# Routing weights of two mixtures of experts: 13 of 16 TensorE products replaced by DMA broadcasts

## The diff under test

Thirteen of the sixteen weight products go: those of the blocks 2 to 7 of the first mixture's experts, and of the experts 1 to 7 of the second. In their place ScalarE copies the turned weights from PSUM to a buffer in SBUF (32 rows of 512), SyncE stores the experts' rows in DRAM, waits for that, and reads each row back broadcast over 64 or 128 partitions, into one of three free buffers (`Q`, `O`, `xnT`) in turn; a buffer is filled again when VectorE has used it. VectorE's multiplication waits for the arrival and takes its second operand from that buffer in SBUF instead of PSUM. The first products stay: two blocks in the first mixture, one expert in the second. SyncE does the first mixture's transfers ahead of the load of part 12, and the second's ahead of the output.

```diff
--- before.py
+++ after.py
@@ -48,6 +48,7 @@
 SPLITS = ((1, 1, 1, 1, 1, 2, 1, 0), (1, 1, 1, 1, 1, 1, 0, 0))
 M0_BLOCKS = L0_E * L0_F // P
 M1_PER = L1_F // P
+M0_SPREAD, M1_SPREAD = 2, 1
 
 
 def blocks_of(n):
@@ -941,6 +942,44 @@
                           ALU.subtract).then_inc(self.c_lo, 1)
 
 
+class SentWeights:
+
+
+
+    def __init__(self, core, n, E, first, plain, slots, of):
+
+        self.core, self.n, self.E, self.first, self.plain, self.slots, self.of = core, n, E, first, plain, slots, of
+        self.scratch = core.nc.dram_tensor(f"comb_scratch{n}", (E, N), F32, kind="Internal").ap()
+        self.plain_ready, self.stored = core.sem("comb_plain"), core.sem("comb_stored")
+        self.arrived = [core.sem(f"weights_arrived{i}") for i in range(len(slots))]
+
+    def scalar(self, act):
+
+        act.activation(self.plain[64:96, :], self.core.bank67[64:96, 1, :], ACT.Copy).then_inc(self.plain_ready, 1)
+
+    def slot(self, s):
+        return self.slots[(self.first + s) % len(self.slots)]
+
+    def counted(self, s):
+
+        return 16 * sum(len(self.of[i]) if i >= 0 else 2 for i in range(s, -self.first - 1, -len(self.slots)))
+
+    def sync(self, sp, slot_free):
+        sp.wait_ge(self.plain_ready, self.n + 1)
+        sp.dma_start(self.scratch, self.plain[64:64 + self.E, :]).then_inc(self.stored, 16)
+        sp.wait_ge(self.stored, 16 * (self.n + 1))
+        for s, experts in enumerate(self.of):
+            if s >= len(self.slots):
+                slot_free(sp, s - len(self.slots))
+            r = P // len(experts)
+            for i, e in enumerate(experts):
+                sp.dma_start(self.slot(s)[r * i:r * i + r, :], self.scratch[e:e + 1, :].broadcast_to([r, N]))\
+                  .then_inc(self.arrived[(self.first + s) % len(self.slots)], 16)
+
+    def wait(self, eng, s):
+        eng.wait_ge(self.arrived[(self.first + s) % len(self.slots)], self.counted(s))
+
+
 class Halves:
 
 
@@ -959,18 +998,20 @@
 
 
     def __init__(self, core, n, f0, d0, w0, blocks, X, combT=None, router=None, out_scale=1.0, natural=1, natural_ready=None,
-                 apart=0, apart_to=None, fillers=2):
+                 apart=0, apart_to=None, fillers=2, sent=None, sent_at=None):
 
 
 
         self.apart, self.apart_to, self.fillers = apart, apart_to, fillers
+
+        self.sent, self.sent_at = sent, [None] * len(blocks) if sent_at is None else sent_at
         self.core, self.n, self.f0, self.blocks, self.X, self.combT = core, n, f0, blocks, X, combT
         self.router, self.out_scale, self.d0 = router, out_scale, d0
         self.F = len(blocks)
         self.halved = self.F - natural
         self.natural_ready = natural_ready
 
-        self.makers = [f for f in range(self.F) if blocks[f]["spread"] is not None
+        self.makers = [f for f in range(self.F) if blocks[f]["spread"] is not None and self.sent_at[f] is None
                        and (f == 0 or blocks[f]["spread"] is not blocks[f - 1]["spread"])]
         self.made = [w0 + sum(m <= f for m in self.makers) for f in range(self.F)]
         if n == 0:
@@ -1099,6 +1140,8 @@
                 self.router.scalar_turned(act)
             if 0 < f <= self.halved:
                 high(f - 1)
+            if f == 1 and self.sent is not None:
+                self.sent.scalar(act)
             if self.apart and f == self.apart + 2:
                 act.wait_ge(self.down_done, self.d0 + self.apart)
                 act.activation(b["y"][:, :], c.bank67[:, 0, :], ACT.Copy).then_inc(self.apart_ready, 1)
@@ -1156,9 +1199,18 @@
             if plain:
                 dve.sem_inc(self.h_ready, 1)
             else:
-                dve.wait_ge(self.w_done, self.made[f])
-                dve.tensor_tensor(b["h"][0:r, i, :], b["hm"][0:r, i, :], c.bank45[0:r, 0, :], ALU.mult)\
+                if self.sent_at[f] is None:
+                    dve.wait_ge(self.w_done, self.made[f])
+                    weights = c.bank45[0:r, 0, :]
+                else:
+                    self.sent.wait(dve, self.sent_at[f])
+                    weights = self.sent.slot(self.sent_at[f])[0:r, :]
+                dve.tensor_tensor(b["h"][0:r, i, :], b["hm"][0:r, i, :], weights, ALU.mult)\
                    .then_inc(self.h_ready, 1)
+
+    def sync(self, sp):
+        self.sent.sync(sp, lambda eng, s: eng.wait_ge(self.h_ready, self.f0 + max(
+            f for f in range(self.F) if self.sent_at[f] == s) + 1))
 
     def natural_half(self, h):
         return self.natural_bank(h)[:, 0:HALF].rearrange("p (t d) -> p t d", d=D)
@@ -1512,11 +1564,21 @@
         for i in range(2):
             m0_blocks[M0_BLOCKS - 2 + i]["d"] = last_down[:, i, :]
             m1_blocks[n1 - 2 + i]["d"] = raw[last_part % RING][:, n1 - 2 + i - parts[last_part][2], :]
+
+        slots = [Q[:, :], O[:, :, :].rearrange("p t d -> p (t d)"), xnT[:, :]]
+        plain = x1[:, :, :].rearrange("p t d -> p (t d)")
+        m0_of = [(2 * b, 2 * b + 1) for b in range(M0_SPREAD, M0_BLOCKS)]
+        m1_of = [(e,) for e in range(M1_SPREAD, L1_E)]
+        sent = [SentWeights(core, 0, L0_E, 0, plain, slots, m0_of),
+                SentWeights(core, 1, L1_E, len(m0_of), plain, slots, m1_of)]
+        m0_sent_at = [None] * (n0 - M0_BLOCKS + M0_SPREAD) + list(range(len(m0_of)))
+        m1_sent_at = [None] * (M1_PER * (1 + M1_SPREAD)) + [s for s in range(len(m1_of)) for _ in range(M1_PER)]
         ffns = [GatedFFN(core, 0, 0, 0, 0, la_blocks, halves[0], natural=f1, fillers=0),
                 GatedFFN(core, 1, f1, 0, 0, m0_blocks[M0_BLOCKS:] + m0_blocks[0:M0_BLOCKS], halves[1], combT,
                          routers[0], natural=2, fillers=0, natural_ready=lambda pe: pe.wait_ge(last_down_ready, 1),
-                         apart=n0 - M0_BLOCKS, apart_to=x)]
+                         apart=n0 - M0_BLOCKS, apart_to=x, sent=sent[0], sent_at=m0_sent_at)]
         ffns.append(GatedFFN(core, 2, f2, n0 - 2, len(ffns[1].makers), m1_blocks, halves[2], combT, routers[1], natural=2, fillers=0,
+                             sent=sent[1], sent_at=m1_sent_at,
                              natural_ready=lambda pe: loaded(pe, f"part{last_part}"), out_scale=1.0 / 3.0))
         sa = SelfAttention(core, 2 * B, norms[6], Q[:, :], V, con, O, x)
 
@@ -1585,6 +1647,8 @@
             @block.sync
             def _(sp):
                 for group, jobs in loads.items():
+                    if group == f"part{2 * RING}":
+                        ffns[1].sync(sp)
                     if group == "la":
                         sp.wait_ge(att[0].mp_done, 1)
                     if group == "mask":
@@ -1597,6 +1661,7 @@
                         into = sem("in_" + group)
                     for to, source in jobs:
                         sp.dma_start(to, source).then_inc(into, 16)
+                ffns[2].sync(sp)
                 for t in range(T):
                     sp.wait_ge(ffn_added, 2 * 2 + t // 2 + 1)
                     sp.dma_start(out.rearrange("(t p) d -> p t d", p=P)[:, t, :], x[:, t, :]).then_inc(stored, 16)
```

## The computation

```python
def _L0_ffn_ref(layer_input, gate_w, w_gate_up, w_down, shared_w_gate, shared_w_up, shared_w_down, shared_gate_w):
    ...
    x = layer_input.reshape(-1, D)
    N = x.shape[0]
    shared = jax.nn.silu(x @ shared_w_gate.T) * (x @ shared_w_up.T) @ shared_w_down.T
    shared = shared * jax.nn.sigmoid(x @ shared_gate_w.T)
    logits = x @ gate_w.T
    probs = jax.nn.softmax(logits.astype(jnp.float32), axis=-1)
    rw, sel = jax.lax.top_k(probs, TOP_K)
    if NORM_TOPK:
        rw = rw / rw.sum(axis=-1, keepdims=True)
    rw = rw.astype(x.dtype)
    combine = jnp.zeros((N, NUM_EXPERTS), x.dtype).at[jnp.arange(N)[:, None], sel].set(rw)
    gu = jnp.einsum('nd,edf->nef', x, w_gate_up)
    g, h = jnp.split(gu, 2, axis=-1)
    h = jax.nn.silu(g) * h
    expert_out = jnp.einsum('nef,efd,ne->nd', h, w_down, combine)
    out = expert_out + shared
    return out.reshape(B, S, D)
```

```python
h = jax.nn.silu(jnp.einsum('td,edf->tef', xf, We1)) * jnp.einsum('td,edf->tef', xf, We3)
routed = jnp.einsum('tef,efd,te->td', h, We2, w)
out = (shared + routed) / (N_SHARED + TOP_K)
```

## The kernel as it stood

| | |
|---|---|
| measured runs | 208.26 and 227.53 us, median 217.89 |
| the profiled execution's own time | 208.78 us |
| its span, slowest core (all cores) | 207.0 us (205.7 to 207.0) |
| granted TensorE clock, by core | 0.998 to 1.000 |
| PE, DVE, ACT, POOL busy | 193.4, 143.1, 109.2, 79.4 us |
| first mixture, second mixture | about 72 to 100 us, 161 to 203 us of the span |
| products that lay out weights (L1009) | 8 in each mixture |
| chain that ended last, 160 us on: L998, L1002 | 25.5%, 25.3% |

### Profiler output for the unedited kernel

How to read it: one execution, slowest core, us unless ns; L and a number is a source line. 1 busy time by engine, 2 the same in 40 slices (tenths; PEclk the granted TensorE clock), 3 DMA queues, 4 the chain that set the end, 5 groups by cost and what they waited for, 6 DMA issues and landing times. The chain is left out here.

```text
span 207.0 us, 4389 instructions; the slowest of 8 cores (205.7 to 207.0 us)
## 1 busy us (share of the span) xinstructions
PE 193.4 (93%) x1656; PEld 129.8 (63%) x1656; DVE 143.1 (69%) x372; ACT 109.2 (53%) x201; POOL 79.4 (38%) x82
## 2 busy tenths in 40 slices
PE   8698999899999998999999999988879989999994
PEld 3265666465585767888645666642455768888883
DVE  3448775857449878878645677487647688888881
ACT  2276779266422154674465776527751655545540
POOL 4297479421422239120289565528902000000000
DMA  5729964600000000000000250000000000000001
GB/s 105 250 71 250 279 221 122 194 1 3 0 0 0 2 5 0 0 0 3 0 0 0 79 150 7 5 0 3 0 3 3 0 0 2 0 3 0 0 0 51
DMA packets 5300, 9.37 MB, mean 45 GB/s; under 512 B 1184, under 2 KB 2592, under 8 KB 5280
## 3 DMA queue, kind: packets, MB, share of 16 engines
q1 hardware_dynamic: 4992, 9.05, 15.4%
q10 hardware_dynamic: 288, 0.05, 0.1%
HBM read 8.83 MB, written 0.26 MB: 44 GB/s over the span
## 5 line engine op out<-in xcount | busy, mean ns | idle before, releaser
L135 PE MATMUL bank<-busy 128*128 128x512 bf16 x131 | 35.4, 395 | 1.0 <-POOL busy L1607 1.0
L1553 POOL TENSOR_TENSOR moe_l<-raw,moe_h 128x768 fp32r<-128x768 f32 (+1 forms) x15 | 26.3, 1761 | 10.2 <-ACT moe_h L1545 10.1
L1096 ACT ACTIVATE work_a<-bank 128x512 f32<-128x512 f32 (+1 forms) x29 | 17.3, 597 | 23.7 <-PE bank L998 23.5
L210 POOL TENSOR_TENSOR rstd<-ve,power 128x2 f32<-128x2 f32 x16 | 11.2, 709 | 40.8 <-DVE ve L188 40.8
L558 DVE TENSOR_REDUCE mneg<-bank 128x8 bf16<-128x1024 f32 x16 | 19.6, 1225 | 8.5 <-PE bank L396 6.2
L1146 DVE TENSOR_TENSOR work_a<-work_a,bank 128x512 f32<-128x512 f32 x24 | 16.5, 687 | 8.0 <-PE bank L1002 7.8
L135 PEld LDWEIGHTS bank<-busy 128*128 128x128 bf16 x131 | 12.8, 103 | 13.3 <-issue 4.2
L418 PE MATMUL bank<-spread,K 64*128 64x256 f32 x128 | 21.1, 408 | 0.0
L328 POOL TENSOR_TENSOR spread<-Q,masks 128x512 f32<-128x512 f32 (+1 forms) x16 | 17.9, 1153 | 3.1 <-DVE spread L328 3.1
L1134 DVE TENSOR_TENSOR work_b<-ffn_h,work_b 128x512 fp32r<-128x512 f32 (+1 forms) x25 | 17.7, 707 | 0.8 <-ACT work_b L1090 0.7
L1160 DVE TENSOR_TENSOR ffn_h<-work_a,bank 128x512 f32<-128x512 f32 x24 | 16.3, 679 | 0.1
(11 more groups left out here) (201 smaller groups left out, 407.6 us busy)
## 6 DMA issues: line engine op xcount, KB each, us to landing
raw<-in_moe_g SPq DMA_DIRECT2D x4, 384.0 KB, 4.2
raw<-in_moe_u SPq DMA_DIRECT2D x4, 384.0 KB, 4.2
raw<-in_moe_d SPq DMA_DIRECT2D x4, 384.0 KB, 3.7
xattn_W<-in_xattn_W SPq DMA_DIRECT2D x2, 320.0 KB, 6.9
rows<-in_rows SPq DMA_DIRECT2D x1, 640.0 KB, 8.5
la_w<-in_la_w SPq DMA_DIRECT2D x1, 533.0 KB, 4.2
ctxT<-in_ctxT SPq DMA_DIRECT2D x2, 256.0 KB, 7.7
raw<-in_moe_g SPq DMA_DIRECT2D x1, 320.0 KB, 7.0
```

What stands on the lines that cost most here:

```text
L135: pe.matmul(bank, self.busy[:, :], cols(self.busy[:, :], 1, 4), start=True, stop=True)
L1096: act.activation(b["sg"][0:r, f % 2, :], c.bank01[0:r, f % 2, :], ACT.Silu, bias=0.0 if k["bg"] is None else k["bg"]).then_inc(self.sg_rea ...
L1553: pool.tensor_tensor(lo, w, f32(hi), ALU.subtract).then_inc(lo_done, 1)
```

## On the chip

Run time went down by 0.91%.

The changed kernel takes 206.91 us in the median against 209.1, a ratio of 0.9909 with a 95% interval of 0.9894 to 0.9923: 1.6 to 2.2 us less, by 209 us. (Some executions of either kernel, with one die at a lower granted clock, take some 222 to 231 us; the two medians count them in, the ratio, its interval and all later comparisons leave them out, and without them the medians are 206.87 and 208.80 us.) The profiled execution took 207.15 us, its span is 205.4 us (cores 203.7 to 205.4), the granted clock 0.998 to 1.000.

The account below looks back on a forecast made before the run. The prediction took TensorE to bound the mixtures: 208.3 us less 13 slots of 0.232 us (3.0 us) gave 205.3 us, with copies and transfers off the path. It predicted 205.4 us, between 203.2 and 208.2.

Parts of the forecast that it names:

- TensorE sets the pace and a product costs a slot of 0.23 us, not the 0.40 us of its record: In the mixtures: TensorE busy for all of 6.00 us; a weight product's price is the distance between starts, about 0.23 us.
- Thirteen slots lie on the path that sets the end: Both mixtures: the change removes 13 weight-product slots from the path, 13 x 0.232 = 3.0 us.
- The copies on ScalarE are off the path: Both mixtures: two added ScalarE copies, of about 0.6 us, lie off the path.
- The first arrival in the second mixture fits with under a microsecond to spare: First expert sent by DMA, second mixture: weights arrive about 171.5 to 172 us, needed by the multiplication at 172.79.
- The forecast's other side: First arrivals, both mixtures: store, read-back and queue sharing take 4 us longer, VectorE then TensorE stall; about 211 us.
- VectorE follows the shorter blocks, and taking the weights from SBUF instead of PSUM changes nothing: Mixtures: VectorE needs 1.75 us per block of three against 2.09 us; reading weights from SBUF changes nothing that matters.

## Looking back

### Why the forecast had the right way and too large a gain

The gain is 12 slots of TensorE, less one copy of ScalarE. Leaving out thirteen weight products forecast 3.0 us; the kernel became 0.9909 (0.9894 to 0.9923) of the time before, 206.91 us in the median, inside the range given and below the forecast gain. By stages the first mixture of experts became 0.57 us shorter (22.57 to 22.00) and the second 1.60 us (37.16 to 35.56), 2.17 us together; late arrivals on some cores take part of that back from the slowest core. Of the forecast 3.02 us (13 x 0.232), one slot that turned into a wait is 0.23 and one copy on ScalarE 0.59; what is left is 2.20. The forecast's sum gives a ratio of 0.986, where it wrote 0.985.

**TensorE sets the pace and a product costs a slot of 0.23 us, not the 0.40 us of its record: right.** Starts of neighbouring matmuls lie 0.232 us apart before and after, TensorE is busy for 6.00 of 6.00 us in both, and the second mixture shrank by 1.60 us for 7 products, 7 x 0.232 = 1.62.

**Thirteen slots lie on the path that sets the end: twelve did.** With the products left out and neither copy nor transfers put in (those blocks were multiplied by rows of weights that lay in SBUF already), the two mixtures together shrank by 2.79 us: 1.16 in the first, which is five slots, and 1.63 in the second, which is seven. The sixth slot of the first mixture is that of the last block. TensorE saved it and waited that long for VectorE's last multiplication in the plain products at the end (twelve of them took 1.57 us instead of 1.34, with the copy and without it). Two paths ended together, and shortening one by a slot more than the other gave nothing. With that product alone put back into the changed kernel the twelve took 1.33 us again, and the mixture's output was added 0.32 us later: TensorE came 0.56 us later to the twelve, a wait of that product for its bank included, and won back the 0.24 us.

**The copies on ScalarE are off the path: wrong for the first mixture, and this is the term that was mis-sized.** The forecast put them at zero; all that it had on ScalarE was its mean load, 2.78 us of 6.00. In the first mixture the 0.59 us copy stands ahead of the silu of block 2, the last shared one, whose input is ready; VectorE works through its own queue in order, so its product for block 2 started 0.40 us late, its low part for that block (the hidden values less their rounded ones) ended 0.64 us late, and TensorE waited for that. Two runs show it from both sides: with the copy moved behind that silu, and the same transfers, the first mixture fell by a further 0.59 us to 21.41, equal to the kernel without any copy; with the copy alone added to the kernel before, it rose by 0.59 us to 23.16. In the second mixture the same copy at the same place cost nothing (37.15 against 37.16 us): there VectorE comes to block 2's product only 0.25 us after the late silu has ended (167.35 against 166.50 + 0.60 us), as its own queue holds it up: the subtraction that makes the low parts of the turned weights, 0.70 us, stands ahead of that product there and behind it in the first mixture.

Part of those 0.59 us looks like VectorE against GpSimd. The low parts of blocks 1 and 2 took some 1.06 and 1.46 us wherever the copy came first, 0.68 and 1.26 wherever it did not, while GpSimd's two multiplications of the keys took 2.98 to 3.00 us in the first case and 3.45 to 3.48 in the second. The Trainium skill, "SBUF — State Buffer", section "Who interferes with whom", says that a VectorE instruction with two SBUF inputs contends with a GpSimd instruction that reads SBUF, and that "Issue order, not op shape, decides who blocks." On the first point the traces agree: of VectorE's operations on these blocks only the low parts, with both inputs in SBUF, were longer, each longer one ended 0.53 to 0.55 us after the GpSimd instruction beside it, and products with one input in PSUM kept their 0.67 to 0.70 us. The order they do not settle. The first multiplication of the keys began ahead of the low part of block 1 both times, by 0.38 us before and 0.78 changed; it took 2.22 us the first time and the low part its usual 0.68, 1.30 the second time and the low part 1.06. (Spans on GpSimd are rough in the profile.) No run here took GpSimd's work away, so the split of the 0.59 us between late start and contention is read from the traces and not tested.

**The first arrival in the second mixture fits with under a microsecond to spare: right on most cores, not on all.** Store to first broadcast took 1.46 to 1.55 us from issue to issue, near the 1.6 us of the output store, but the first broadcast landed after 3.2 to 5.2 us, by core, where the forecast took 3.1. On four cores of the changed kernel VectorE did not wait, on a fifth it waited 0.15 us and the mixture was no longer for it; on the other three, with waits of 0.55 to 0.67 us, the mixture took 0.1 to 0.2 us longer, and 0.6 longer on two cores that waited 1.02 and 1.04 us with the first mixture's copy moved. Over the runs with transfers the first 0.42 to 0.45 us of such a wait were free, and only what went beyond them lengthened the mixture. The slowest core, which the time is taken from, was such a core in the profiles of the changed kernel and of the one with the copy moved (35.67 and 36.15 us against 35.55), though not in that of the one with a product put back. Apart from this the transfers cost nothing: without them the second mixture took 35.53 us. No later arrival was waited for in either mixture in any of these runs, and in the first the weights of the first sent block had landed 3.5 us or more ahead of their use. The forecast's other side, 4 us over the rows and some 211 us, did not come: the first landing was at most 2.1 us over its 3.1 in the changed kernel, on some cores only. Why some cores' broadcasts land later than others' was not tested.

**VectorE follows the shorter blocks, and taking the weights from SBUF instead of PSUM changes nothing: right.** The multiplication took 0.68 to 0.69 us from either. VectorE's busy time rose from 5.25 to 5.42 us of 6.00 at the faster pace.

What stays open: 2.17 us by stages against 1.6 to 2.2 us by the measured ratio. Late arrivals explain a part; the cores' starts differ by 0.8 to 2.1 us within one execution, by run, so a tenth or two cannot be placed.

### What to carry to other kernels

Price a product on a full TensorE by the distance between starts, and count it only where no second engine's path ends at the same place: the last slot freed turned into a wait. An instruction added to an engine that is half idle is free only where the next engine is not yet waiting for what stands behind it; look at its place in the queue, not at the engine's load. Here a 0.59 us copy moved by one block was worth 0.59 us in one mixture, and at the unmoved place it cost nothing in the other. A transfer that replaces on-chip work should be given the spread of its landing over the cores (3.2 to 5.2 us here), not one row's figure, since the slowest core sets the time.

### What the runs showed of the hardware

VectorE and GpSimd traded time over instructions that read SBUF: when two of VectorE's fp32 operations with both inputs in SBUF came 0.40 and 0.44 us later, they took 0.38 and 0.20 us longer and GpSimd's concurrent pair 0.48 us less, and each longer one ended 0.53 to 0.55 us after the GpSimd instruction beside it, on all cores. And of three 256 KB broadcast reads of one 2 KB row each, issued within a microsecond, the first landed after 3.2 us on one core and 5.7 us on another of the same execution; 3.1 us for 256 KB, read from the kernel before, lies at the lower end of that.
